# Four chained sequence layers on one core: the attention's output projection moved from the end of TensorE's slot to its middle

## What was changed

The call of `project_out` moves up within TensorE's slot: it stood behind the transpose of h (`turn_lstm`), and stands now behind the queries and ahead of the attention's transposes (`turn_att`). The functions and the programs of the other engines stay as they are.

```diff
                 if slot == 7:
                     pe.wait_ge(relay_out_done, 1)
                     prime(ps_lstm, G, wq_hi[:, 0, 0:G].bitcast(f32))
+                c, h = divmod(slot - OUT, CHUNK)
+                if 0 <= c < CHUNKS and h < 2:
+                    project_out(c, h)
                 u = step_of(slot, TURN)
                 if u is not None:
                     turn_att(u)
@@
                     project_gates(v)
                 if t is not None:
                     turn_lstm(t)
-                c, h = divmod(slot - OUT, CHUNK)
-                if 0 <= c < CHUNKS and h < 2:
-                    project_out(c, h)
                 if slot + 1 < SLOTS:
                     rnn_inputs(slot + 1)
```

## The computation

```python
x = x + rnn(x, cond, L0_Wx, L0_Wh, L0_b)            # h = tanh(h @ Wh + x_t @ Wx + b)
x = x + attention(x, cond, WQ, WK, WV, WO, biases)  # 16 heads of 64, scores over 4 places
x = x + lstm(x, cond, L2_Wx, L2_Wh, L2_b)           # a = x_t @ Wx + h @ Wh + b; i, f, o, g
x = x + rnn(x, cond, L3_Wx, L3_Wh, L3_b)

def attention(x, ax, ...):
    q, k = x @ WQ + bq, x @ WK + bk                 # (64, 64, 16, 64)
    K = [relay key, k[t-1], k[t], k[t+1]]; V = [relay value, k[t-1], k[t], k[t+1]]
    alphas = softmax(q . K / 8)
    return (alphas . V).reshape(64, 64, 1024) @ WO + bo
```

## Baseline

| | before |
|---|---|
| time, median of 3 | 755.42 us (754.97 to 757.84) |
| the profiled execution's own time | 756.53 us |
| its span | 754.7 us |
| TensorE matmul busy | 695.3 us (92%) |
| VectorE busy | 594.0 us (79%) |
| ScalarE busy | 446.9 us (59%) |
| GpSimd busy | 419.1 us (56%) |
| granted TensorE clock | 0.99 |
| chain that ended last, by engine | PE 49%, DVE 20%, ACT 12%, issue 9%, DMA 6%, POOL 2% |

### Profiler output for the unedited kernel

One profiled execution on the slowest core, in us unless ns is written; L12 is line 12 of the kernel. 1 busy time (PEld: TensorE's weight loads), 2 busy tenths in 40 slices (PEclk: granted clock), 3 DMA queues, 4 the chain that ended last, 5 costly groups with the idle time before them and its releaser, 6 DMA issues.

```text
span 754.7 us, 12927 instructions
## 1 busy us (share of the span) xinstructions
PE 695.3 (92%) x4222; PEld 476.7 (63%) x4222; DVE 594.0 (79%) x965; ACT 446.9 (59%) x1025; POOL 419.1 (56%) x452
## 2 busy tenths in 40 slices
PE   5797889999999999999999999999999999896985
PEld 3565666667665767666676767666676757573642
DVE  1379998888979898879979798888889798888321
ACT  3334456666657575666666575756666675655562
POOL 0008775665656665566646566556656566556101
PEclk9999999999999999999999999999999999999998
DMA  8533111011102121111112121211111011100000
GB/s 314 194 92 119 29 36 29 22 29 43 43 16 57 28 56 29 36 36 43 43 22 56 22 56 30 55 24 35 43 43 44 18 44 24 43 1 14 16 15 15
DMA packets 21474, 36.10 MB, mean 48 GB/s; under 512 B 3488, under 2 KB 11296, under 8 KB 20768
## 3 DMA queue, kind: packets, MB, share of 16 engines
q1 hardware_dynamic: 21408, 35.27, 17.2%
HBM read 14.29 MB, written 4.19 MB: 24 GB/s over the span
## 4 chain that ended last, share of the span: by engine, by line
PE 49%; DVE 20%; ACT 12%; issue 9%; DMA 6%; POOL 2%; SPq 0%; DVEq 0%; ACTq 0%; POOLq 0%
PE ps_lstm L808 10%; DMA key<-key 6%; DVE weighing L668 5%; PE ps_k L829 5%; PE ps_k L831 4%; DVE score L675 4%; PE ps_k L830 4%; PE ps_rnn L779 4%; PE ps_o L829 3%; PE ps_o L830 3%; PE ps_o L831 3%; PE ps_rnn L786 3%; ACT key L446 3%; ACT gates L427 2%; ACT gate_x L407 2%
## 5 line engine op out<-in xcount | busy, mean ns | idle before, releaser
L308 POOL TENSOR_TENSOR att<-relay_weight,relay_d 128x512 f32<-128x512 f32 x64 | 68.2, 1066 | 116.7 <-DVE relay_weight L635 109.6
L808 PE MATMUL ps_lstm<-lstm_wh,h 128*64 128x512 f32 x512 | 123.0, 601 | 10.0 <-ACT h L436 7.9
L668 DVE TENSOR_TENSOR weighing<-ps_q,key 128x1536 f32<-128x1536 f32 (+1 forms) x84 | 113.7, 1373 | 10.4 <-DMA key<-key 6.2
L313 POOL TENSOR_TENSOR weighing<-weighing 128x512 f32<-128x512 f32 x64 | 86.0, 1344 | 56.4 <-DVE weighing L647 56.4
L647 DVE TENSOR_TENSOR weighing<-ps_w,key 128x1536 f32<-128x1536 f32 (+1 forms) x84 | 113.4, 1369 | 1.1
L675 DVE TENSOR_REDUCE score<-weighing 128x24 f32<-128x1536 f32 x64 | 112.2, 1753 | 2.2
L407 ACT ACTIVATE gate_x<-ps_k 64x512 f32<-64x512 f32 x128 | 75.9, 593 | 54.7 <-PE ps_k L831 53.9
L318 POOL TENSOR_TENSOR att<-weighing 128x512 f32<-128x512 f32 x64 | 83.9, 1311 | 9.5 <-POOL weighing L315 0.4
L315 POOL TENSOR_TENSOR weighing<-weighing,att 128x512 f32<-128x512 f32 x64 | 82.3, 1285 | 0.0
L358 ACT ACTIVATE rows<-ps_rnn 128x256 f32<-128x256 f32 (+1 forms) x80 | 27.1, 339 | 87.6 <-PE ps_rnn L786 87.3
L292 POOL TENSOR_TENSOR xd<-X,cond 128x256 f32<-128x256 f32 x32 | 23.6, 738 | 96.1 <-DVE X L613 96.1
(11 more groups left out here) (110 smaller groups left out, 1670.5 us busy)
## 6 DMA issues: line engine op xcount, KB each, us to landing
key<-key SPq DMA_DIRECT2D x128, 128.0 KB, 2.2
out<-X SPq DMA_DIRECT2D x16, 256.0 KB, 2.5
X<-x_in SPq DMA_DIRECT2D x10, 256.0 KB, 3.0
rnn_w<-rnn_in SPq DMA_DIRECT2D x2, 512.0 KB, 5.7
key<-wk_in SPq DMA_DIRECT2D x1, 1024.0 KB, 7.0
weighing<-wq_in SPq DMA_DIRECT2D x1, 1024.0 KB, 10.7
lstm_wh<-wv_in SPq DMA_DIRECT2D x1, 1024.0 KB, 13.6
X<-x_in SPq DMA_DIRECT2D x1, 1024.0 KB, 15.6
```

The lines of the kernel that those rows point to most:

```text
L313: nc.gpsimd.tensor_tensor(mix[:, 0], mix[:, 0], mix[:, 1], ALU.add).then_inc(mix_pair, 1)
L668: last = nc.vector.tensor_tensor(prod[:, j:j + n], ps_q[:].unsqueeze(1).broadcast_to([P, n, HALF]), key[:, h, a:a + n], ALU.mult)
L808: last = nc.tensor.matmul(ps_lstm[half * N:(half + 1) * N], h2[:, k], lstm_wh[:, k, half], start=False, stop=(k == KT - 1), skip_group_che ...
```

## Timing with the edit

Run time stayed within half a per cent, up by 0.34%.

The changed kernel took 759.54 us (median of 19 runs, 757.76 to 762.65), the kernel before 757.18 us (median of 19 runs, 754.97 to 759.61). The ratio is 1.0034, with a 95% interval of 1.0023 to 1.0045: slower by about a third of a per cent (0.0034 x 757.2 = 2.6 us; the medians differ by 2.4 us). The profiled executions took 758.80 and 756.53 us, with spans of 756.9 and 754.7 us.

The account below looks back on a forecast made before the run. The prediction took TensorE to bound the kernel, busy for 92% of the span. From 755.4 us, 5 us gained on the seed wait and 8 us lost waiting for h gave about 758.5 us, range 753 to 764 us.

Parts of the forecast that it names:

- The seed wait goes, some 5 us gained: Ahead of TensorE's gate projection: the 5.7 us wait for ScalarE's seeding of its bank goes nearly whole, some 5 us gained.
- The wait for h doubles, some 8 us lost: Ahead of the LSTM's matmuls: slots with a projection end like those without, adding some 8 us to 7.9 us of waits.
- The later h holds back VectorE in the next slot, 0 to 2 us: In the next slot: VectorE's addition of h and what follows come later, the gate bank's seed has little to spare; 0 to 2 us.
- The projection's operands are there in time: At the moved output projection on TensorE: its operands come from the slot before and should be there in time; no size given.
- The sum, 755.4 - 5 + 8, about 758.5 us: Whole kernel: 755.4 us before, 5 us gained on the seed wait, 8 us lost waiting for h, about 758.5 us.
- within 0.5%: Whole kernel's time against before: chance 0.43 for within 0.5%, 0.17 for faster by more, 0.40 for slower by more.
- The strongest other side: VectorE's lag no longer reaches TensorE, its slack halves the h waits: 755.4 - 5.7 + 2, about 751.5 us; no own chance.

## Looking back

### Why the prediction was right

In each slot, one round of TensorE's program, ScalarE copies the gate inputs out of a PSUM bank, seeds the LSTM's bank, and copies the LSTM's state h, for which TensorE's next LSTM matmuls wait. The measured cost of the change, +0.34% or 2.6 us, is the difference of two larger terms, both named ahead. The main cause is the end of the slot: with the output projection moved away from it, nothing on TensorE covers ScalarE's tail (two copies of the gate inputs, the seed of the LSTM's bank, the copy of h), and the LSTM's next matmuls wait for h. Shown by taking one 0.6 us copy out of that tail: with the projection moved the kernel then took 748.78 us against 756.80 us for the kernel before (ratio 0.9891, where the change as it is has 1.0034), while the same copy taken out of the kernel before changed nothing that could be measured (755.69 against 756.80 us, ratio 0.9989, interval 0.9965 to 1.0013).

The mechanism was right, and the size in part by luck. Both terms were sized from the idle time that the profile lists, and both came out too small. By the steps between the starts of the matmuls, summed over all slots, the wait for h cost 14.6 us, of which 3.7 us only took the place of waits for the seed that were there before: some 10.9 us net, where 8 were forecast. The covered seed waits gave 7.3 us, where 5 were forecast. The two errors nearly cancel: about 3.5 us remain, where the forecast had 3.

- *The seed wait goes, some 5 us gained.* Right in place, too small in size. The listed wait of the gate projection for its seeded bank fell from 5.7 to 1.0 us; by steps 7.3 us were gained. They belong to the first of the two projections in each period of four slots, where the slot is 0.53 us shorter: moving that one alone gave 754.77 against 757.52 us.
- *The wait for h doubles, some 8 us lost.* Right in place, too small in size. The listed wait rose from 7.9 to 16.8 us; by steps it was 14.6 us more, 10.9 net. In the steady slots the step from the recurrent matmuls to the LSTM's grew from 0.86 to 1.12 us after a first projection and to 1.26 us after a second, much as it was before the change in slots without a projection, as forecast. Where one recurrent layer runs alone it grew by 1.1 to 1.25 us, which the forecast didn't have apart. Moving the second projection alone, which uncovers h's tail after it and shortens the first projection's slot by 0.09 us only, gave 762.64 against 757.52 us.
- *The later h holds back VectorE in the next slot, 0 to 2 us.* It happened once, and elsewhere the opposite did. In slot 60 the gate projection's seed came later, and the step ahead of it grew from 0.56 to 1.01 us. In the other slots that a late h precedes, TensorE itself came later and waited less for the seed: in slot 64, for one, that step shrank from 1.50 to 0.35 us.
- *The projection's operands are there in time.* Right but for the start: one wait of 0.7 us for att_lo stands in the trace after, and before the change the attention's transposes had one of 0.8 us for it in the same early slots.
- *The sum, 755.4 - 5 + 8, about 758.5 us.* Measured were 759.54 us, with the kernel before at 757.18 us: 2.4 us between the medians for 3.1 forecast (758.5 less 755.4), and a ratio within 0.5%, which had the highest chance. That two terms of about 11 and 7 us leave so small a remainder makes the sign hang on each of them, and terms read at some 70% of their size need not have kept it.
- *The strongest other side, that slack on VectorE halves the h wait and the time falls to 751.5 us* (its own sum, 755.4 - 5.7 + 2, gives 751.7). It did not happen: the step from the recurrent matmuls to the LSTM's went from 0.86 to 1.27 us in the slot shown, the full amount. VectorE's slack can't help, since the late copy is ScalarE's own and TensorE waits for it directly.

Two other causes were tested and fell. The attention's transposes come 2.8 us later in the change and ScalarE waits 100.7 us for them instead of 11.5; with the projection put behind those transposes the wait was 16.2 us and the time 760.60 us (ratio 1.0046 to the kernel before). Nor is breaking up TensorE's sequence a cost that matters here: with half of every projection in each place, which makes one more block in each slot that has a projection, the kernel took 747.95 us against 756.80 us.

Where the loss lies is another matter than its cause. In the 40 steady slots from 19 to 58 gain and cost cancel to 0.3 us in all; of the 3.5 us that the trace after loses from slot 10 on, 2.3 us come from slot 59 on and 0.9 us in slots 10 to 18. Left open is the exact give and take in those first and last slots, which single profiled executions don't separate from their own variation: over the eight kernels profiled, slot 10 begins anywhere from 77.2 to 81.0 us, though none differs from the others before it.

### What to carry to other kernels

In a software pipeline, filler work of the bounding engine covers the latency of others wherever it stands, so moving it uncovers one wait as it covers another. Measure both in the slots that have the filler and in those that don't: in the steady slots the difference between those two kinds was the price of the move. Look at the run-in and the run-out too: here the steady slots came out even, and the loss lay mostly at the end, where half as wide matmuls cover less. If the waits are shorter than the filler (here 0.4 and 0.7 us against 2.8 us), split it: half in each place covered both and gave 1.25%, where either place as a whole was the worse.

### What the runs showed that was not expected

The idle time that the profile lists ahead of a matmul understates TensorE's short waits. Before the change a seed wait listed as 0.45 us lengthened the step between the starts from 0.35 to 1.05 us, that is by 0.70 us; after it, a wait for h is listed with 0.23 us where the step grew by 0.41 us; and before it, in a slot that follows one without a projection, the LSTM's matmuls started 0.26 us later (1.12 us behind the recurrent ones for 0.86) with no wait listed. Over the whole kernel the listed wait for h rose by 8.9 us where the steps grew by 14.6 us, and the listed wait for the seed fell by 4.7 us where the steps shrank by 11.1 us. The Trainium skill ("Perfetto Trace Analysis", the summary of the profiler's window by engine type) says that TensorE's end is an estimate; the trace agrees in that a printed length of 0.40 us stands on matmuls issued 0.23 us apart. Steps from start to start are the safer measure of a wait on this engine.
